# Attention pass in ticks of four pairs on row and column tiles of TensorE, folded width transform, last pass from a ring of 16 tiles

### Which function is being tuned?

```
def attention(vid):                      # vid (4, 512, 512, 64), patches of 8x8 pixels
    x = to_patches(vid) + modulator      # 64 tokens of 64 channels
    q, k, v = split(x @ w_qkv.T + b_qkv) # 4 heads of 16 channels
    p = softmax(q * 16**-0.5 @ k.T)      # 64x64 per head
    return from_patches((p @ v) @ w_proj.T + b_proj)

def spectral(x):                         # 512x512x64 per image
    s = rfftn(x)[32 modes of h, 17 modes of w]
    return irfftn(einsum('imn,mnio->omn', s, W))

x = x + attention(group_norm(x))         # 32 groups of 2 channels
x = x + spectral(group_norm(x))
```

### Which lines change?

In pass 2 a tick still has four pairs, but each stage handles all four in one set of instructions. The q and k projections are plain float32 matmuls on 64x64 tiles of the array. Scores are matmuls on tiles of 32 rows by 64 columns, values and sums on tiles of 32 columns, with v in block diagonal form. Normalising is one multiply of all four pairs. The width transform is done for even and odd modes apart, on the sum and the difference of the image's two sides, which GpSimd forms. The strips are taken from the middle of the image on, so that the last four stay in the on-chip ring. Constants, the first weights of pass 3 and three quarters of its input are loaded during pass 1 or 2. Pass 3 mixes with the weights as the stationary operand and turns the result with matmuls rather than DMAs. Pass 4 uses plain float32 matmuls on two row tiles, six PSUM banks for output and 16 tiles, of which four are never stored and twelve are loaded in pass 3.

```diff
 TensorE, pass 2:
-                nc.tensor.matmul(dst, w_hi[:, i, :], hi, start=True, stop=False)
-                nc.tensor.matmul(dst, w_hi[:, i, :], lo, start=False, stop=False)
-                return nc.tensor.matmul(dst, w_lo[:, i, :], hi, start=False, stop=True)
+            def project_qk(s, c):
...
+                wait_item(pe, xt_sum, s, -1, NG, NG)
+                wait_item(pe, qk_ok, s, -1, NC, c)
+                tok = xt[:, (s - 1) % XT, CH * c:CH * (c + 1), :]
+                for i in range(2):
+                    for odd in range(2):
+                        for ab in range(2):
+                            rows, to = slice(64 * ab, 64 * ab + 64), 64 * (ab ^ odd)
+                            o = 512 * odd + P * i
+                            last = nc.tensor.matmul(qk_banks[to:to + 64, o:o + P], w_qk[rows, i, 64 * ab:64 * ab + 64],
+                                                    tok[rows, odd::2, :], start=True, stop=True)
+                last.then_inc(qk_ps, 1)
...
+            def scores(s, t):
...
                 wait_item(pe, kh_ok, s, -1, NC, t + 1)
-                wait_item(pe, qd_ok, s, -1, NC, t + 1)
-                wait_item(pe, shift_ok, s, -1, NU, unit - 1)
-                for j in range(UP):
-                    pair = UP * u + j
-                    last = nc.tensor.matmul(score_bank[u][:, j * 256:(j + 1) * 256], q_diag[:, t % 2, pair, :],
-                                            k_heads[:, t % 2, pair].rearrange("p h n -> p (h n)"),
-                                            start=True, stop=True)
+                wait_item(pe, qk_ok, s, -1, NC, t + 1)
+                wait_item(pe, shift_ok, s, -1, 2 * NC, 2 * t)
+                wait_item(pe, probs_ok, s, -1, NU, UN * (t - 1))
+                for twin in range(UP):
+                    for odd in range(2):
+                        for half in range(2):
+                            for g in range(2):
+                                rows = slice(64 * half + 32 * g, 64 * half + 32 * g + 32)
+                                to, o = 64 * (half ^ odd), 512 * (2 * half + g) + P * twin
+                                last = nc.tensor.matmul(score_banks[to:to + 64, o:o + P],
+                                                        qk_sb[rows, t % 4, odd, 0, twin, :],
+                                                        k_heads[rows, t % 4, odd, twin].rearrange("p h n -> p (h n)"),
+                                                        start=True, stop=True)
                 last.then_inc(score_ps, 1)
...
+            def turn(s, t):
...
+                wait_item(pe, shift_ok, s, -1, 2 * NC, 2 * t + (3 if live(s, -1, t + 1) else 2))
+                for u in range(UN):
+                    wait_item(pe, probs_ok, s, -1, NU, UN * t + u - 1)
+                    for twin in range(UP):
+                        for g in range(2):
+                            o = 512 * u + (2 * twin + g) * P
+                            last = nc.tensor.transpose(score_banks[:, o:o + P],
...
+            def values(s, t):
...
+                for pair in range(CH):
+                    for ab in range(2):
+                        for g in range(2):
+                            o = 64 * ab + 32 * g
+                            nc.tensor.matmul(value_bank[o:o + 32, pair * N:pair * N + N],
+                                             v_diag[:, t % NC, 2 * pair + g, ab].rearrange("p h k -> p (h k)"),
+                                             probs[:, t % 2, ab ^ (pair % 2), pair // 2, g, ab, :], start=True, stop=True)
...
+                        last = nc.tensor.matmul(value_bank[o:o + 32, CH * N:2 * CH * N],
+                                                ones_diag[:].rearrange("p h k -> p (h k)"), every, start=True, stop=True)
...
             def tick(s, c):
+                scores(s, c - 2)
...
+                project_out(s, c)
+                project_v(s, c)
+                project_qk(s, c)
+                if c in (2, 6):
+                    width_transform(s, c // 4)
+                turn(s, c - 3)
+                values(s, c - 4)
 ScalarE, pass 2:
-                nc.scalar.activation(flat(lg[0:64]), flat(ps[64:128, :, 0]), ACT.Ln)
-                nc.scalar.activation(flat(lg[64:128]), flat(ps[0:64, :, 1]), ACT.Ln).then_inc(log_ok, 1)
+                nc.scalar.activation(flat(log_sum), value_bank[:, CH * N:2 * CH * N], ACT.Ln).then_inc(log_ok, 1)
...
             def tick(s, c):
+                move_qk(s, c)
+                if c in (2, 6):
+                    move_modes(s, c // 4)
+                exponentials(s, c - 3)
+                spread_v(s, c)
+                inverse_sums(s, c - 4)
+                if c % 2 == 1:
+                    square(s, c)
 VectorE, pass 2:
+            def less_maximum(s, t, half):
...
+                rows = score_banks[:, 1024 * half:1024 * half + 1024].rearrange("p (g a n) -> p g a n", g=2, n=N)[:, :, 0:CH]
+                nc.vector.tensor_reduce(peak[:, t % 2, half], rows, axis=AX.X, op=ALU.max).then_inc(peak_ok, 1)
...
+                nc.vector.tensor_tensor(shifted[:, t % 2, half].rearrange("p g w h n -> p g (w h) n"), rows,
...
-                for g in range(2):
-                    rows = slice(64 * g, 64 * g + 64)
-                    last = nc.vector.tensor_tensor(weighted[rows, slot], ps[rows, :, g], inv_sum[rows, slot], ALU.mult)
-                last.then_inc(weighted_ok, 1)
...
+                one = lambda x: x.rearrange("p a (k j) -> p a k j", j=4)
+                nc.vector.tensor_tensor(heads[:, ring, :, w:w + CH, :].rearrange("p k a j -> p a k j"),
+                                        one(value_bank[:, 0:CH * N].rearrange("p (a n) -> p a n", n=N)),
+                                        one(inv_sum[:, t % 2]), ALU.mult).then_inc(heads_ok, 1)
...
             def tick(s, c):
+                less_maximum(s, c - 2, 0)
+                normalise(s, c - 5)
+                less_maximum(s, c - 2, 1)
+                residual(s, c)
 GpSimd, pass 2:
-                    for ab in range(2):
-                        last = nc.gpsimd.tensor_scalar(q_diag[:, c % 2, :, 64 * ab:64 * ab + 64], q,
-                                                       half_mask[:, ab:ab + 1], 1.0, ALU.mult, ALU.mult)
...
-                    for h in range(NH):
+                for h in range(2):
+                    last = nc.gpsimd.tensor_scalar(k_heads[:, c % 4, :, :, h, :], qk_sb[:, c % 4, :, 1], b_q[:, 1:2],
+                                                   head_mask[:, h:h + 1], ALU.add, ALU.mult)
 TensorE, pass 4:
-                            nc.tensor.matmul(y_bank[q % 4][:], w_hi[:, i, :], at, start=True, stop=False)
-                            nc.tensor.matmul(y_bank[q % 4][:], w_lo[:, i, :], at[0:KW], start=False, stop=True)\
-                                .then_inc(y_ps, 1)
+                    for i in range(4):
+                        for half in (1, 0):
...
+                            rows = slice(64 * half, 64 * half + KW)
+                            at = lines[rows, b % 2, PS * strip:PS * (strip + 1), :].rearrange("k r c -> k (r c)")
+                            nc.tensor.matmul(y_bank[n % YB][:], inv_w[rows, i, :], at, start=True, stop=True).then_inc(y_ps, 1)
+                    if b + 1 < BLOCKS:
+                        line_group(b + 1, pair)
```

More of the change, by code:

```diff
@@ L49 @@
 RING = 4
+XT = 3
+MQ = 4
+QUADS = M1 // MQ
+EARLY = 2
+HELD = 6
+TILES = 16
+EVEN = 2 * ((M2 + 1) // 2)
 EPS = 1e-5
@@ new lines, in program @@
+        consts, late_consts = sem("consts"), sem("late_consts")
+        xt_loaded = [sem(f"xt_loaded{i}") for i in range(XT)]
+        w_loaded = [sem(f"w_loaded{i}") for i in range(QUADS)]
+        y_loaded = [sem(f"y_loaded{i}") for i in range(HQ)]
+        x1_loaded = [sem(f"x1_loaded{i}") for i in range(TILES)]
+        pass1(nc, ext, stats1, ones, group_avg, shared, k, consts, xt_loaded, S)
+        pass2(nc, ext, x1, y1, stats1, sqsum, ones, xs, shared, early_w, k, consts, late_consts, xt_loaded, w_loaded,
+              y_loaded, S)
@@ L133, in program @@
         with ExitStack() as late:
             back = sb(late, "back", [P, C, KW])
[L135 to L140, removed]
+            room = sb(late, "room", [P, (HELD - EARLY) * MQ, M2, C])
+            tiles = (xs, shared, early_w, room)
+            pass3(nc, ext, x1, y1, sqsum, group_avg, tiles, k, late_consts, w_loaded, y_loaded, x1_loaded, back, H)
@@ new lines, in program, with image, x_transposed, output_order @@
+            pass4(nc, ext, x1, tiles, k, x1_loaded, back, out, H)
+def image(s, S):
+    return (s + S // 2) % S
+def x_transposed(shared, s):
+    return shared[:, s % XT * WP * N:(s % XT + 1) * WP * N]
+def output_order(H):
+    order = []
+    for block in reversed(range(H // 2 // min(P, H))):
+        for i in range(8):
+            order += [16 * block + 8 + (i + 4) % 8, 16 * block + i]
+    return order
+def output_tile(tiles, u):
+    xs, shared, early_w, room = tiles
+    v = u % TILES
```

(164 more changed lines are left out.)

834 lines of the change are left out of this document (332 added, 502 removed).

### What did one profiled run look like?

One profiled execution on the slowest core, in us unless ns is written; L12 is line 12 of the kernel. 1 busy time (PEld: TensorE's weight loads), 2 busy tenths in 40 slices (PEclk: granted clock), 3 DMA queues, 4 the chain that ended last, 5 costly groups with the idle time before them and its releaser, 6 DMA issues. The chain is left out here.

```text
span 4225.6 us, 84410 instructions; the slowest of 8 cores (4214.1 to 4225.6 us)
## 1 busy us (share of the span) xinstructions
PE 3794.1 (90%) x26750; PEld 3219.0 (76%) x26750; DVE 3642.8 (86%) x6379; ACT 3406.4 (81%) x8947; POOL 2561.9 (61%) x3844
## 2 busy tenths in 40 slices
PE   8879999999999999999999999999999999994499
PEld 1168888888888888888888888888888888883343
DVE  8979999999999999999999999999999999982344
ACT  5659999999999999999999999999999999992210
POOL 0056777777777677777777777777777777761000
PEclk9989999999999999999999999999999999996655
DMA  9921111111111111111111111111011111106397
GB/s 322 315 85 42 62 62 62 62 52 60 44 62 62 62 62 62 62 55 55 46 43 42 42 42 43 42 42 42 24 41 43 42 42 42 42 3 172 133 306 251
DMA packets 57496, 335.83 MB, mean 79 GB/s; under 512 B 8164, under 2 KB 13604, under 8 KB 20200
## 3 DMA queue, kind: packets, MB, share of 16 engines
q1 hardware_dynamic: 57064, 330.43, 22.5%
HBM read 258.56 MB, written 71.57 MB: 78 GB/s over the span
## 5 line engine op out<-in xcount | busy, mean ns | idle before, releaser
L753 POOL TENSOR_SCALAR q_diag<-q_sb,half_mask 128x256 f32<-128x256 f32 x1024 | 554.9, 554 | 1023.6 <-ACT k_sb L591 1023.2
L438 PE MATMUL score_bank<-k_heads,q_diag 128*128 128x256 f32 x4096 | 1077.3, 385 | 59.2 <-POOL k_heads L757 56.3
L470 PE MATMUL value_bank<-probs,v_ones 128*128 128x128 f32 x8192 | 1082.7, 275 | 2.3 <-DVE weighted L659 2.3
L757 POOL TENSOR_SCALAR k_heads<-k_sb,head_mask 128x256 f32<-128x256 f32 x2048 | 1058.1, 532 | 0.0
L470 PEld LDWEIGHTS value_bank<-probs,v_ones 128*128 128x128 f32 x8192 | 996.5, 192 | 2.6 <-ACT probs L550 1.6
L659 DVE TENSOR_TENSOR weighted<-value_bank,inv_sum 64x256 f32<-64x256 f32 x2048 | 853.8, 417 | 47.2 <-ACT inv_sum L570 31.2
L641 DVE TENSOR_REDUCE peak<-score_bank 128x8 f32<-128x512 f32 x1024 | 706.8, 690 | 148.5 <-PE score_bank L438 124.0
L438 PEld LDWEIGHTS score_bank<-k_heads,q_diag 128*128 128x128 f32 x4096 | 700.3, 190 | 149.0 <-POOL k_heads L757 94.0
L570 ACT ACTIVATE inv_sum<-log_sum,other_head 128x128 f32<-128x128 f32 x2048 | 714.7, 396 | 33.1
L645 DVE TENSOR_TENSOR shifted<-score_bank,peak 128x512 f32<-128x512 f32 x1024 | 708.2, 692 | 34.9
L453 PE MATMUL turn_bank<-ident,shifted 128*128 128x128 f32 x4096 | 621.4, 274 | 41.3 <-ACT probs L550 31.9
(11 more groups left out here) (136 smaller groups left out, 4975.6 us busy)
## 6 DMA issues: line engine op xcount, KB each, us to landing
p_x<-in_x SPq DMA_DIRECT2D x64, 1024.0 KB, 7.6
xt<-in_x_t SPq DMA_DIRECT2D x64, 1024.0 KB, 6.1
xs<-in_x SPq DMA_DIRECT2D x64, 1024.0 KB, 8.9
x<-xs SPq DMA_DIRECT2D x32, 1024.0 KB, 4.0
p_x<-x SPq DMA_DIRECT2D x32, 1024.0 KB, 10.3
out<-p_x SPq DMA_DIRECT2D x32, 1024.0 KB, 9.8
wt<-in_w_mix SPq DMA_DIRECT2D x8, 2176.0 KB, 30.3
y<-width_modes SPq DMA_DIRECT2D x64, 68.0 KB
```

The costliest lines, as they stand in the source:

```text
L438: last = nc.tensor.matmul(score_bank[u][:, j * 256:(j + 1) * 256], q_diag[:, t % 2, pair, :], k_heads[:, t % 2, pair].rearrange("p h n -> ...
L470: last = nc.tensor.matmul(value_bank[u][:, o:o + P], v_ones[:, t % 4, UP * u + j, g:g + 2].rearrange("p b k -> p (b k)"), probs[:, unit % ...
L753: last = nc.gpsimd.tensor_scalar(q_diag[:, c % 2, :, 64 * ab:64 * ab + 64], q, half_mask[:, ab:ab + 1], 1.0, ALU.mult, ALU.mult)
L757: last = nc.gpsimd.tensor_scalar(k_heads[:, c % 2, :, h, :], k, head_mask[:, h:h + 1], 1.0, ALU.mult, ALU.mult)
```

### What were the times without the change?

| | |
|---|---|
| time, median of 3 runs | 4228.88 us (4226.88 to 4229.03) |
| span of the profiled execution, slowest core | 4225.6 us |
| its TensorE (PE) busy | 3794.1 us, 90% |
| its VectorE (DVE) busy | 3642.8 us, 86% |
| its ScalarE (ACT) busy | 3406.4 us, 81% |
| its GpSimd (POOL) busy | 2561.9 us, 61% |
| pass 2, until about | 3832 us |
| pass 3, until about | 3962 us |

### Did it help?

The kernel now needs 31.1% less time.

The kernel takes 2913.71 us (median of 3 runs, 2906.61 to 2924.46) against 4228.88 us before. The ratio is 0.6893, with a 95% interval of 0.6866 to 0.692. The profiled execution had a span of 2922.7 us on its slowest core.

A forecast was written before the change was run, and what follows sets the result against it. TensorE was to decide, working in order in a chain through four shared banks, at 5.4 us a tick. Attention 2765, pass 3 90, pass 4 170 and the rest 270 made 3295, 3280 us with shorter starts; range 2960 to 3680.

The forecast's parts named there:

- TensorE's records overlap on tiles, 4.5 us of work a tick: Attention: 92 tiled records at some 30 ns and 16 whole ones at 107 ns give TensorE 4.5 us a tick.
- A chain of scores, VectorE, transposes and exponentials makes the tick 5.4 us: Attention: four shared banks chain 0.9, 1.5, 0.85 and 1.3 us, plus handovers and in-order TensorE; 5.4 us a tick.
- VectorE falls to 4.2 us: Attention: VectorE keeps maxima, subtractions, residual and one strided multiply of 256 elements at 1.05 us; 4.2 us a tick.
- Passes 3 and 4 take 260 us together: After attention: pass 3 falls from 130 to about 90 us, pass 4 from 264 to about 170, set by transfers.
- The way to the other side, the low clock throughout attention: Attention: small tiles keep TensorE at the low clock, 9 us a tick, about 5100 us; chance of slower 0.10.
- The range: Whole kernel: 2960 to 3680 us in 8 of 10 cases, around the predicted 3280 us.

### Why was the prediction right in direction and 366 us too high?

**Main cause of the measured outcome.** TensorE's work, done in program order, set the tick of attention, and matmuls on tiles of the array cut it from 6.23 to 4.48 us; the tick (four pairs of patches) fell from 6.95 to 4.67 us and 512 of them by 1169 of the 1315 us gained. The cut is in scores (1.72 to 0.62 us) and in values with their sums (1.78 to 1.01). With the scores' operands all on one row tile, and number and order of the matmuls and the places of their outputs unchanged, the set of scores took 2.07 us in place of 0.62 and the kernel 3597.0 us, 683 us more; as 2.07 us is above the 1.72 of before, not all of that is part of the gain. With the value matmuls merely ordered so that one column tile gets four in succession, values and sums took 1.76 us, as before the change, and the kernel 3226.3 us, 312 us more.

The relief of the other engines was not the cause, but it was needed. With TensorE's 6.23 us in each tick, only 0.72 of the 6.95 us could go by helping others, and halving the maximum in the kernel before, about 0.5 us of VectorE's work a tick, gave 35 us. Yet VectorE and ScalarE were busy for 6.4 and 6.3 us of each tick, more than the new tick has; they now are for 3.4 and 3.7. No run combined the new matmuls with the old work of these two.

**TensorE's records overlap on tiles, 4.5 us of work a tick: right in the sum, by two misses that cancel.** The price of a tiled record was read from the mixing, where records on column tiles took 26 ns each of busy time, and 92 of them at 30 ns with 16 whole-array ones at 107 ns came to 4.5 us (2.76 + 1.71). Measured: 4.48 us, but 2.37 for the 92 tiled ones, 26 ns each, and 2.11 for the 16 whole ones, 132 ns each. That the sum agrees within 1% is luck; that tiles overlap is not. The Trainium skill, page "TensorE: Matmul & The Clock Gate", section "Part 3: Packing small matmuls — row/col tiling", tells of matmuls on different row groups running at once, with 3.07 times the speed measured for four row tiles at 512 columns. The trace agrees in kind: 2.07 us against 0.62 for the same 32 score records of 128 columns is 3.3 times.

**A chain of scores, VectorE, transposes and exponentials makes the tick 5.4 us: the step that failed.** The prediction gave this chain 0.9, 1.5, 0.85 and 1.3 us, 4.55 in all, and allowed 0.85 us more for handovers and for TensorE working in order. So it set the tick 0.9 us above its own sum of TensorE's work. The tick was 4.35 us without a width transform, 5.04 with one, and 4.67 in the mean. In the kernel after, the way from scores to scores is 0.80 us until the maximum starts (0.62 of scores and 0.18 of handover), 1.41 to the end of the subtraction, 0.10 to the transposes, 0.72 until the exponentials start (they need half of the transposes only), 1.08 for them, and 0.24 to the next scores. The four pieces are 3.83 us and the handovers 0.52. All of TensorE's other sets run beside the other engines' parts, so its order adds nothing.

The steps of one round add up to the tick whatever sets it. How tight the chain is shows in its handovers. With half of v left out TensorE does wait for the subtraction, and the handover is 0.06 us in place of 0.10; in ticks with a width transform the scores follow the exponentials after 0.14 us in place of 0.24. The chain thus needs about 4.2 us, just under TensorE's 4.35: the larger of the two is the tick, where the prediction put an allowance on top of both. The difference between 5.4 and 4.67 us, over 512 ticks, is 375 us, all of the miss. That VectorE's part is only just hidden was shown by runs: leaving out half of v, 0.22 us of TensorE's work a tick, gave 23 us of the 113 it could, and taking the maximum over half of the keys as well gave 71 more. The part from the transposes to the next scores was not tested by a run.

**VectorE falls to 4.2 us: too high, without effect.** The strided multiply of 256 elements was put at 1.05 us at the pace of the head sums, whose mean was 554 ns for 128 elements. It takes 414 ns, and the groups of VectorE add up to near 3.6 us a tick. The head sums were not slow by their stride. Before, they took 291 ns at the least and 1332 at the most. The timeline of the kernel before shows one of the long ones beside GpSimd's:

```profile
1202.37 1.32 DVE L668 TENSOR_TENSOR heads<-weighted 128x128 f32<-128x128 f32 x1
```

```profile
1202.25 1.29 POOL L765 TENSOR_TENSOR x_lo<-xs,x_hi 128x512 fp32r<-128x512 f32 x1
```

VectorE's addition started 0.12 us after GpSimd's instruction and ended 0.15 us after its end at 1203.54. Both its inputs lay in SBUF; the new multiply reads one from PSUM, and its 512 executions lie between 414 and 425 ns. The other head sums behave alike. Of the 1024 on this core, the 280 that started while GpSimd was idle took 291 to 323 ns, and the 317 that started during one of its 1.3 us instructions (there are three kinds) took 711 to 1332 ns and ended 0.14 to 0.15 us after it; the remaining 427 started during its shorter ones. The Trainium skill, page "SBUF — State Buffer", section "SBUF: two separate sides", states that a VectorE operation with two SBUF inputs and a GpSimd operation that reads SBUF take a shared port pair in turn, each for the whole instruction. The trace agrees, by those times; no run here took GpSimd's instructions away.

**Passes 3 and 4 take 260 us together: right.** They were forecast at 90 and 170 us. In the kernel after attention ends near 2660 us, the last pass starts its first matmul at 2746.5 and the span ends at 2922.7: about 86 and 176 us. The 256 output matmuls of the last pass were busy for 102.5 us in place of 201.2, the half that was forecast for two row tiles. In the last 120 us the DMA engines were 98% busy at 334 GB/s and TensorE 72.5 us, so the transfers set that stretch. In the mixing both were full, and which of them sets it stays open.

**The way to the other side, the low clock throughout attention, did not come.** The granted clock there is 1.00, with small tiles and large ones. In the mixing it was 0.60 before (the 20 us from 3920) and is 0.50 now (the 20 us from 2700), with TensorE busy throughout.

**The range** began at 2960 us, which needs a tick of about 4.8 us. It had no case in which TensorE's sum simply was the tick, though the sum stood in the prediction: with 4.5 us in place of 5.4 its own terms give some 2820 us, nearer to the 2913.7 measured.

### What carries over to other kernels?

Count TensorE's cost by the time from one start to the next, not by records: here a tiled record cost 15 to 68 ns, by its shape, and a whole one 132. A row of the old trace that already uses tiles gives a first price only. When several engines pass data round in a ring while each has other work to do in between, compare the ring's length with the busiest engine's sum and take the larger, here 4.35 us of TensorE against about 4.2 of the ring; an allowance on top of both counts the same time twice. An engine that is nine tenths busy may still only be keeping pace with another: take work from it before calling it the limit. Relieve it all the same if the new tick is to be shorter than its own work.

### What did the runs show that was not expected?

The order of small matmuls mattered for the column tiles and hardly for the row tiles. Eight records in succession on one column tile cost values 0.7 us a tick, while eight in succession on one row tile (four on each column half) cost scores 0.06, where all 32 on one row tile cost 1.45. Why the engine overlaps across row groups so far apart, and not across column tiles, stays open.

Between the 4.48 us of work and the mean tick of 4.67 there remain 0.19 us. Some 0.03 of them come from the ticks with a width transform, which are 0.11 us longer than TensorE's work. The rest is in 80 of the 511 ticks, each at least 0.25 us longer than usual and the longest 4.0; 68 of these are among the last three of the eight ticks of scores in a strip, and for most of these waits the profile shows no releaser. In the kernel with the slower values 11 ticks are so long, and in the one with scores on one row tile 5. So these gaps are hardly TensorE's own: they shrink when it has more to do. What is late in them was not looked into.
